# First layer's keys turned by DMA transposes with the second half's query moved ahead, and the second layer's query and key weights joined into one matrix

**Profiler page.** The page is one execution under the profiler, slowest core; times in us unless marked ns, Lnnn a source line. Parts: engine busy times, 40 slices in busy tenths (PEclk is TensorE's granted clock), DMA queues, the critical chain, the costliest instruction groups (busy, mean ns, idle before and its releaser), DMA issues.

```text
span 529.0 us, 11517 instructions
## 1 busy us (share of the span) xinstructions
PE 482.1 (91%) x4578; PEld 318.3 (60%) x4578; DVE 397.8 (75%) x868; ACT 364.3 (69%) x667; POOL 208.9 (39%) x198
## 2 busy tenths in 40 slices
PE   4989999999989999999999999998899978679996
PEld 2656566565666765566676555576577645346664
DVE  4798569998676639976896898678855586997764
ACT  3653599798878765568999656767799845355553
POOL 4898566778611125510000653011000034356564
PEclk9999989999999999999999999989999997999999
DMA  8400003222257000003100000000079100039700
GB/s 300 99 12 1 2 1 61 41 42 41 40 110 132 2 0 1 1 1 80 25 1 1 1 2 2 1 1 1 2 174 224 32 0 2 2 85 204 160 1 22
DMA packets 34566, 25.30 MB, mean 48 GB/s; under 512 B 21868, under 2 KB 27472, under 8 KB 34256
## 3 DMA queue, kind: packets, MB, share of 16 engines
q1 hardware_dynamic: 34080, 24.17, 20.4%
q10 hardware_dynamic: 432, 0.39, 0.3%
HBM read 20.43 MB, written 0.79 MB: 40 GB/s over the span
## 4 chain that ended last, share of the span: by engine, by line
PE 63%; DVE 26%; ACT 6%; issue 3%; POOL 2%; DMA 1%; POOLq 0%; ACTq 0%; DVEq 0%
PE acc L1292 6%; PE acc L1293 6%; PE acc L1294 6%; PE bk L1222 6%; PE sco L1257 5%; PE sco L1259 5%; PE sco L1258 5%; DVE p_lo L813 5%; DVE mx L817 4%; DVE mx L768 3%; ACT p_hi L598 2%; PE sco L1424 2%; PE sco L1425 2%; PE sco L1426 2%; PE bk L1436 1%
## 5 line engine op out<-in xcount | busy, mean ns | idle before, releaser
L813 DVE TENSOR_TENSOR p_lo<-p_f,p_hi 128x512 f16<-128x512 f32 x141 | 100.5, 727 | 53.1 <-ACT p_f L599 52.7
L817 DVE TENSOR_REDUCE mx<-bk 128x1 f32<-128x512 f32 (+1 forms) x156 | 96.9, 662 | 15.6 <-PE bk L1222 15.3
L414 POOL TENSOR_TENSOR p_lo<-p_f,p_hi 128x512 f16<-128x512 f32 x63 | 74.9, 1191 | 72.7 <-ACT p_f L599 72.5
L447 POOL TENSOR_TENSOR p_lo<-p_f,p_hi 128x512 f16<-128x512 f32 x42 | 48.9, 1165 | 107.1 <-ACT p_hi L661 107.1
L598 ACT ACTIVATE p_hi<-sco,ck 128x512 f16<-128x512 f32 (+1 forms) x102 | 70.8, 694 | 27.9 <-PE sco L1259 25.5
L598 ACT ACTIVATE p_hi<-sco 128x512 f16<-128x512 f32 (+1 forms) x102 | 61.0, 598 | 36.4 <-PE sco L1259 34.5
L1292 PE MATMUL acc<-h_val,p_hi 128*128 128x128 f16 (+1 forms) x408 | 74.1, 220 | 8.1 <-DVE p_lo L813 5.6
L1292 PE MATMUL acc<-c_val,p_hi 128*128 128x129 f16 (+1 forms) x408 | 75.1, 220 | 4.7 <-DVE p_lo L813 2.1
L1293 PE MATMUL acc<-c_val,p_hi 128*128 128x128 f16 (+1 forms) x408 | 75.0, 221 | 0.0
L1294 PE MATMUL acc<-c_val,p_lo 128*128 128x129 f16 (+1 forms) x408 | 74.9, 220 | 0.0
L1294 PE MATMUL acc<-h_val,p_lo 128*128 128x128 f16 (+1 forms) x408 | 74.0, 220 | 0.0
(11 more groups left out here) (277 smaller groups left out, 1251.2 us busy)
## 6 DMA issues: line engine op xcount, KB each, us to landing
ctx_nat<-in_ctx_dram SPq DMA_DIRECT2D x2, 1024.0 KB, 8.5
ctx_nat<-cw_rows SPq DMA_DIRECT2D x2, 1024.0 KB, 13.7
h_val<-cw_rows SPq DMA_DIRECT2D x2, 1024.0 KB, 14.0
ctx_nat<-cw_rows SPq DMA_DIRECT2D x2, 512.0 KB, 6.1
c_val<-cw_rows SPq DMA_DIRECT2D x2, 512.0 KB, 18.3
h_val<-cw_rows SPq DMA_DIRECT2D x2, 512.0 KB, 5.9
h_key<-cw_rows SPq DMA_DIRECT2D x2, 512.0 KB, 19.3
c_val<-cw_rows SPq DMA_DIRECT2D x4, 192.0 KB, 17.0
```

The lines of the kernel that those rows point to most:

```text
L414: nc.gpsimd.tensor_tensor(p_lo[:, c % GRP, :], p_f[:, c % GRP, :], p_hi[:, c % GRP, :], ALU.subtract).then_inc(sem("p_low_pool"), 1)
L447: nc.gpsimd.tensor_tensor(p_lo[:, s, :], p_f[:, s, :], p_hi[:, s, :], ALU.subtract).then_inc(sem("hid_lo"), 1)
L813: V.tensor_tensor(p_lo[0:n, s, :], p_f[0:n, s, :], p_hi[0:n, s, :], ALU.subtract).then_inc(sem("p_low"), 1)
L817: V.reduce_max(mx[:, j, g:g + 1], bank[:, 0:n], axis=AX.X).then_inc(sem("mx"), 1)
```

**Timings so far.**

- median of 3 runs: 529.76 us
- profiled execution: time, span: 530.75 us, 529.0 us
- PE busy: 482.1 us (91%)
- DVE busy: 397.8 us (75%)
- ACT busy: 364.3 us (69%)
- POOL busy: 208.9 us (39%)
- chain that ended last: PE 63%, DVE 26%, ACT 6%, issue 3%, POOL 2%, DMA 1%

**Task.**

```python
# layer 0 attention: plain keys and values
q = layernorm(x) @ Wq.T + bq;  k = ctx @ Wk.T + bk;  v = ctx @ Wv.T + bv
x = x + tanh(g_xattn[0]) * softmax(q @ k.T / sqrt(128)) @ v
x = x + tanh(g_ffn[0]) * gated_cell_ffn(layernorm(x))
# layer 1 attention: text and audio normed, keys masked
t = layernorm(layernorm(x), g_t, b_t);  a = layernorm(ctx, g_a, b_a)
q = t @ Wq + bq;  k = a @ Wk + bk;  v = a @ Wv + bv
w = softmax(where(mask == 0, -1e9, q @ k.T / sqrt(128)))
x = x + tanh(g_xattn[1]) * layernorm(w @ v, g_p, b_p)
x = x + tanh(g_ffn[1]) * moe(layernorm(x))
```

**Patch.**

- The turning matmuls and their copies are gone. ScalarE scales the context (`full`), GpSimd subtracts neighbouring groups (`k_f`), ScalarE rounds the differences to fp16 (`diff`), GpSimd takes the remainder (`d_lo`), and SP issues 13 + 13 DMA transposes of 128x512 fp16 (`turn_keys`). The scratch is the idle `p_f`, `p_hi` and `p_lo`.
- Three of the four context loads are issued from ScalarE's queue, and the value low parts (`low_v`) come later on GpSimd, eight of them inside phase 0.
- The second half's layer 0 query is built in the opening. The maxima of that half in phase 0 begin at tile 1, not 6.
- `joined` multiplies `Wq` and `Wk` of layer 1, gains and centring once into `m1`, and the biases into a few columns; `mid` then has one 512-column matmul where there were three, and half the one-column matmuls. The maxima of phases 1 and 2 begin at tile 22, not 24.

```diff
-        MX0, MXN = 24, 3
+        MX0, MXN = 22, 3
+        LOW_V = {4: 5, 6: 6, 11: 7, 15: 8, 22: 9, 26: 10, 29: 11, 31: 12}
...
-            if ph == 0 and 6 <= i < 43:
-                n = [2 if m > 11 and m % 2 == 0 and m < 41 else 1 for m in range(6, 43)]
+            if ph == 0 and 1 <= i < 43:
+                n = [2 if m % 4 == 3 else 1 for m in range(1, 43)]
...
+            def turn_keys(half, g):
+
+                t0, n = span(g)
+                sp.wait_ge(sem("d_lo" if half else "d_hi"), g + 1)
+                if g >= 4:
+                    sp.wait_ge(sem(f"key{half}_{g % 4}"), 16 * (g // 4))
+                sp.dma_start(c_key[:, half, t0:t0 + n, :], (d_lo if half else d_hi)[g][:, 0:n * D], transpose=True).then_inc(
+                    sem(f"key{half}_{g % 4}"), 16)
...
+            for g in range(1, NG + 1):
+                t0, n = span(g)
+                pool.wait_ge(sem("v_f"), g // 2 + 1)
+                nc.gpsimd.tensor_tensor(k_f[:, t0:t0 + n, :], v_f[:, t0:t0 + n, :], v_f[:, t0 - GRP:t0 - GRP + n, :],
+                                        ALU.subtract).then_inc(sem("k_f"), 1)
+                if g == 1:
+                    column_root(0)
+            inv_root(1)
+            for g in range(NG + 1):
+                t0, n = span(g)
+                pool.wait_ge(sem("d_hi"), g + 1)
+                if g:
+                    pool.wait_ge(sem("k_f"), g)
+                if g > 2:
+                    pool.wait_ge(sem(f"key1_{(g - 3) % 4}"), 16 * ((g - 3) // 4 + 1))
+                nc.gpsimd.tensor_tensor(d_lo[g][:, 0:n * D].rearrange("p (t d) -> p t d", t=n), (k_f if g else v_f)[:, t0:t0 + n, :],
+                                        d_hi[g][:, 0:n * D].rearrange("p (t d) -> p t d", t=n), ALU.subtract).then_inc(sem("d_lo"), 1)
...
-                pe.wait_ge(sem("ct_out"), UNITS.index(("hi", g)) + 1)
+                pe.wait_ge(sem(f"key0_{g % 4}"), 16 * (g // 4 + 1))
...
+            def joined(part):
+
+                if part == 0:
+                    pe.wait_ge(sem("in_u"), 16 * 13)
+                    pe.wait_ge(sem("in_v"), 16 * len(COLS))
+                    pe.wait_ge(sem("mx"), 4 * (NG + 1))
+                    T.transpose(b7[:, 0:D], wq1[:, :], ident[:, :])
+                    T.matmul(b7[:, D:D + 1], wraw[:, 7, :], C["L1_xattn_ln_a_b"], start=True, stop=True)
+                    T.matmul(b7[:, D + 1:D + 2], wq1[:, :], C["L1_xattn_ln_t_b"], start=True, stop=True).then_inc(sem("m1_ps"), 1)
+                    return
+                pe.wait_ge(sem("m1_sb"), part)
+                if part == 1:
+                    T.matmul(b7[:, 0:D], W["L1_xattn_Wk"], wqT, start=True, stop=True)
+                    T.matmul(b7[:, D:D + 1], wqT, UK, start=True, stop=True)
+                    T.matmul(b7[:, D + 1:D + 2], W["L1_xattn_Wk"], QB, start=True, stop=True).then_inc(sem("m1_ps"), 1)
+                else:
+                    T.matmul(b7[:, 0:D], mk1, cent[:, :], start=True, stop=True)
+                    T.matmul(b7[:, D:D + 1], ones[:, :], E1, start=True, stop=True)
+                    T.matmul(b7[:, D + 1:D + 2], cent[:, :], Z1, start=True, stop=True).then_inc(sem("m1_ps"), 1)
...
-                        if i in (1, 3, 4):
-                            query0(1, (1, 3, 4).index(i))
-                        elif i == 5:
+                        if i == 0:
+                            pe.wait_ge(sem("q_lo"), 2)
                             pe.wait_ge(sem("cq"), 2)
...
+                        elif i in (45, 48):
+                            joined(i // 48)
...
-                    T.matmul(b7[:, :], wq1[:, :], opT[:, :], start=True, stop=True).then_inc(sem("q1"), 1)
-                elif i == 19:
-                    pe.wait_ge(sem("q1_sb"), h + 1)
-                    T.matmul(b6[:, :], W["L1_xattn_Wk"], qT[:, :], start=True, stop=True).then_inc(sem("g0"), 1)
-                elif i == 21:
-                    pe.wait_ge(sem("g0_sb"), h + 1)
+                    if h == 0:
+                        pe.wait_ge(sem("m1_sb"), 3)
                     for q in range(QT):
-                        T.matmul(b7[:, q:q + 1], opT[:, q * D:(q + 1) * D], C["L1_xattn_ln_a_b"], start=True, stop=False)
-                        T.matmul(b7[:, q:q + 1], qT[:, q * D:(q + 1) * D], C["L1_xattn_bk"], start=False, stop=True)
-                    T.matmul(b6[:, :], cent[:, :], opT2[:, :], start=True, stop=True).then_inc(sem("qc"), 1)
+                        T.matmul(b7[:, q:q + 1], opT[:, q * D:(q + 1) * D], W1, start=True, stop=True)
+                    T.matmul(b6[:, :], m1, opT[:, :], start=True, stop=True).then_inc(sem("qc"), 1)
```

More of the change, by code:

```diff
@@ L119, in build @@
         k_f = h_key[:, :, :, :].rearrange("p s t d -> p (s t d)").bitcast(F32).rearrange("p (t d) -> p t d", t=NT)
-        qT = gt[:, 0, :]
+        d_hi = [p_f[:, :, :].rearrange("p g q -> p (g q)").bitcast(F16)[:, g * 512:g * 512 + 512] for g in range(8)] + [
+            p_hi[:, g, :] for g in range(GRP)] + [p_lo[:, 0, :]]
+        d_lo = [p_lo[:, 1 + g % 3, :] for g in range(NG + 1)]
+        wqT, mk1, m1 = (wraw[:, i, :] for i in range(3))
+        UK, QB, W0, W1, E1, Z1, K1, C1 = (wraw[:, 3, i:i + 1] for i in range(8))
         opT2 = gt[:, 2, :]
@@ L210, in pool_low @@
         def pool_low(c):
-            own = P0_LOW + [ph * NT + t for ph in (1, 2) for t in range(MX0 + 1, 43)]
+            own = P0_LOW + [ph * NT + t for ph in (1, 2) for t in range(MX0 + 1, MX0 + 19)]
             return c in own, sum(m <= c for m in own)
         def mx_plan(ph, i):
-            if ph == 0 and 6 <= i < 43:
-                n = [2 if m > 11 and m % 2 == 0 and m < 41 else 1 for m in range(6, 43)]
-                k = sum(n[:i - 6])
-                return k, [((k + m) % (2 * NG + 2) // 2, (k + m) // (2 * NG + 2) * 2 + (k + m) % 2) for m in range(n[i - 6])]
+            if ph == 0 and 1 <= i < 43:
+                n = [2 if m % 4 == 3 else 1 for m in range(1, 43)]
+                k = sum(n[:i - 1])
+                return k, [((k + m) % (2 * NG + 2) // 2, (k + m) // (2 * NG + 2) * 2 + (k + m) % 2) for m in range(n[i - 1])]
             if ph in (1, 2) and i >= MX0:
@@ L231, in build @@
         GROUPS = [(0, 2), (2, 5), (5, 9), (9, 13)]
[L234 to L240, removed]
         def span(g):
@@ L272, in _ @@
             sp.dma_start(C[COLS[1]], a[COLS[1]].rearrange("(d o) -> d o", o=1)).then_inc(sem("in_bk"), 16)
-            for c, (lo, hi) in enumerate(CHUNKS):
-                sp.dma_start(ctx_nat[:, lo:hi, :], cmain[:, lo:hi, :]).then_inc(sem(f"in_c{c}"), 16)
+            lo, hi = CHUNKS[0]
+            sp.dma_start(ctx_nat[:, lo:hi, :], cmain[:, lo:hi, :]).then_inc(sem("in_c0"), 16)
             sp.wait_ge(sem("clr"), 1)
@@ L280, in _ @@
             sp.dma_start(xres[:, 1], a["x"].rearrange("a (h p t) d -> (a h) p t d", p=128, t=QT)[1]).then_inc(sem("in_x1"), 16)
+            def turn_keys(half, g):
[5 more added lines that the diff above has]
+                    sem(f"key{half}_{g % 4}"), 16)
+            for g in range(4):
+                turn_keys(0, g)
             for i, n in list(enumerate(WNAMES))[1:]:
@@ L283, in _ @@
             sp.dma_start(gw[:, :], a["L1_ffn_gate_weight"]).then_inc(sem("in_w"), 16)
+            for g in range(4, 7):
+                turn_keys(0, g)
             for n in COLS[2:]:
@@ L289, in _ @@
             sp.dma_start(lt4[:, :], a["c_lt4"]).then_inc(sem("in_k"), 16)
+            for g in range(7, NG + 1):
+                turn_keys(0, g)
+            for g in range(NG + 1):
+                turn_keys(1, g)
             sp.dma_start(cent[:, :], a["c_cent"]).then_inc(sem("in_u"), 16)
@@ L363, in _, with column_root @@
             inv_root(0)
[L365 to L389, removed]
+            def column_root(c):
                 lo, hi = COLUMNS[c]
@@ L395, in column, with low_v @@
                 nc.gpsimd.tensor_tensor(ck[:, 3, lo:hi], ck[:, 2, lo:hi], mhalf[:, lo:hi], ALU.pow).then_inc(sem("k_inv"), 1)
+            def low_v(g):
+                t0, n = span(g)
+                pool.wait_ge(sem("c_hi"), g // 2 + 1)
+                nc.gpsimd.tensor_tensor(c_val[:, t0:t0 + n, C_L:C_L + D], v_f[:, t0:t0 + n, :], c_val[:, t0:t0 + n, C_F:C_F + D],
+                                        ALU.subtract).then_inc(sem("v_lo"), 1)
+            for g in range(1, NG + 1):
[6 more added lines that the diff above has]
+            inv_root(1)
+            for g in range(NG + 1):
+                t0, n = span(g)
+                pool.wait_ge(sem("d_hi"), g + 1)
[5 more added lines that the diff above has]
+                                        d_hi[g][:, 0:n * D].rearrange("p (t d) -> p t d", t=n), ALU.subtract).then_inc(sem("d_lo"), 1)
+            for g in range(4):
+                if g == 2:
+                    pool.wait_ge(sem("dg"), 1)
+                low_v(g)
+            def column(c):
+                lo, hi = COLUMNS[c]
+                if c:
+                    column_root(c)
```

(168 more changed lines are left out.)

31 lines of the change are left out of this document (8 added, 23 removed).

**Effect.** New time over old: 0.9873, so faster.

The changed kernel takes 523.68 us (median of 4 runs, 523.4 to 525.74) against 529.85 us for the kernel before beside it (529.18 to 530.19): a ratio of 0.9873, 95% interval 0.9831 to 0.9914. It is faster by 6.2 us, a little over half of the 11.3 us that were forecast, and inside the range. Ratios are formed from executions in the chip's usual state alone, so one can differ a little from the quotient of the two medians beside it.

What follows compares the result with a forecast made beforehand. VectorE's maxima bound the opening, and TensorE is 97% busy in phases 1 and 2. Terms: 1.5 + 5 - 2.5 + 6.4 = 10.4 us, perhaps 1 us more: 518.5 us, 8 in 10 between 511 and 526 us.

Steps and rivals of the forecast that it cites:

- Phases 1 and 2: TensorE 97% busy: 4.4 us from float32 matmuls, 1.8 from one-column matmuls, about 1 from waits, less 0.8 joining: 6.4 us gained.
- The joining steps: Phase 0: the first two parts of the joining cost 1.5 us; the third, in phases 1 and 2, costs 0.8 us.
- Phase 0: Loses the second half's query, 4 us, and gains 1 us from smoother maxima; 2.5 us of costs stand against that.
- GpSimd's extra pieces: Phase 0: eight more value pieces on GpSimd, about 1.2 us each, may hold up some tiles, 1 us.
- The opening: To about 49 us, bound by VectorE's maxima; 26 transposes need about 33 us of SP, ending near 44 us; 1.5 us gained.
- the run-up: Before phase 0: perhaps 1 us more gained from a shorter run-up.
- The idle time that the turning matmuls were to give back: Opening: VectorE's maxima idle 4.0 us waiting for TensorE; removing the turning matmuls pays at most that.
- The first turned keys: Opening: the first turned group, behind the context loads, may come late; no separate size given.
- The strongest other way: Opening: transposes during context streaming land far slower than 2.5 us, low parts end near 65 us, time 534 us; slower 0.08.

**Why the prediction was right about the direction, and nearly twice too large.**

**Main cause.** The time fell because the second layer's query and key weights were multiplied into one matrix, which shortens the middle of phases 1 and 2 and lets their maxima begin two tiles earlier. With that alone, keys turned by matmuls and the query where it was, the kernel took 526.25 us beside 531.38 us, a ratio of 0.9876 (0.9834 to 0.9917), against 0.9873 (0.9831 to 0.9914) for the whole change. The rest of the change nearly cancels in its two halves: phase 0 became 6.1 us shorter (93.6 to 87.5 us) and began 5.2 us later (first exponential at 59.1 instead of 53.9 us).

**Phases 1 and 2: held.** The prediction took two 512-column float32 matmuls of 1.1 us in each half, half of the one-column matmuls and some waits out of a TensorE that is 97% busy: 6.4 us less. The two phases became 5.2 us shorter, in the changed kernel and with the join alone (192.4 to 187.2 us). TensorE's busy time in them fell by 3.5 us and its idle time by 1.7 us, so less came from the work and more from the waits than the 5.4 and 1 us that were put down. The joining steps were charged 1.5 us in phase 0; that phase lasted 93.6 us with them and without them. Net, 4.9 us was forecast and 5.2 us came.

**Phase 0: right in kind, too small.** The second half's query leaving phase 0, and the maxima spread from tile 1, were put at 5 us, less 1 us for GpSimd's extra pieces. With matmul keys and the query ahead phase 0 lasted 86.3 us, 7.3 us less than with the join alone. GpSimd's eight value pieces raised its work in phase 0 from 63 to 75 us and were a rival limit, but when the phase was let start earlier, by moving small loads out of SP's queue, it lasted 85.3 us, no longer. Neither the 1 us charged for these pieces nor the 1.5 us for the joining shows.

**The opening: the step that failed.** "The 26 need about 33 us of SP, which ends near 44 us, just ahead of the last maxima", and so 1.5 us gained and 1 us in the run-up. The last transpose was issued at 59.1 us, and phase 0 started 5.2 us late. In the traces the 5.2 us fall into three: the maxima ended 1.8 us later, the shift after them took 2.6 us longer, and 0.9 us more passed up to the first exponential, which waited for GpSimd's last low part. The idle time that the turning matmuls were to give back did not come: VectorE waited 3.9 us before its maxima, against 4.0 us. A transpose was priced rightly (1.2 us to issue, 2.4 us to land); what was missed is what stands around the 26 in one queue, and what else changed in the opening:

- The sum counted transposes alone. SP also issues 22 small loads among them at nearly half a microsecond each, 14 of them in a row for 6.8 us, so its queue took 48.3 us from the first transpose to the last, where 33 us were counted. With twelve of these issued by ScalarE and two put behind the transposes, the kernel took 519.41 us, a ratio of 0.9779 (0.9723 to 0.9835), and phase 1 began 3.2 us sooner, at 143.4 instead of 146.6 us. About 0.9 us of this came while TensorE's granted clock was 0.50 in the changed kernel and 1.00 in that one, and is not separated from the queue.
- The Trainium skill, DMA: Bandwidth & Descriptors, section Issuing engines are not separate DMA queues, calls the sequencer time that several issuing engines save usually small beside the DMA itself. The trace agrees for one small load, 0.43 us to issue and 1.9 us to land; a transpose takes 1.2 and 2.4 us. What counted here was the sum in one queue: 14 such issues held the later transposes up for 6.8 us.
- The low keys go through three buffers, each free only when its transpose has landed. The last high part and the 13 low ones took 19.5 us, and 20.8 us with the small loads moved; 14 issues of 1.26 us would be 17.6 us, so by the traces this ring of buffers cost 2 to 3 us of the queue.
- The first turned keys came late, as the prediction said they may, without a figure of its own. The first context piece landed 8.2 us after its issue, and VectorE's first maximum began at 16.8 us, against 14.8 us before. This is read from the traces alone; no run undid it.
- The shift after the maxima took 4.9 us of VectorE (51.7 to 56.5 us), against 2.3 us before (49.9 to 52.2 us). GpSimd now makes low parts beside nearly all of it, where before it stood idle from 50.9 to 52.5 us. That this is the cause is read from the traces, and not shown by a run made for it. In the kernel with matmul keys and the norm on ScalarE, GpSimd's run ended at 52.5 us, within the shift, and the shift took 2.3 us.

The strongest other way, low parts ending near 65 us, was close to what the opening did (61.4 us). Its mechanism and its price, 534 us, were wrong: it took transposes that land slowly, where landing was 2.4 us, and let phase 0 start later by the whole delay. The low parts came 17 us after the 44 us of the forecast, yet the maxima and the shift held phase 0 until 56.5 us anyway.

**What stays open.** With the small loads moved, phase 0 still started at 58.1 us; the late first piece and the shift beside GpSimd are the likely rest, not separated. So is the share of TensorE's clock in the first tiles of phase 0. The stretch from phase 3 to the end varied between 186.3 and 189.1 us in kernels that do the same there.

**What to carry to other kernels.**

When work is moved from an engine to DMAs, list everything that the issuing queue holds in that stretch, with its issue times, and add the ring of buffers that feeds it; the price of one transpose does not tell when the last one is through. Try parts of a joint change by themselves: here a change of weights, worth about 5 us, could have stood alone, and the costly rebuilding of the opening added next to nothing until the small loads were moved. Where matrices meet only through a product, multiply them once and shorten the serial middle of every later phase.

**What was not expected of the hardware.**

A small VectorE operation can wait through a whole run of GpSimd operations. With the second half's norm put on VectorE beside GpSimd's subtractions, four `tensor_scalar` of 128x128 float32 took 7.38 us in all, the longest 6607 ns where the median is 340 ns. It ran from 44.73 to 51.34 us, and GpSimd's run of subtractions ended at 51.26 us. The line's durations (min/median/max) in that kernel:

```profile
L710 DVE TENSOR_SCALAR nrm<-xres,lnmv,lnrs x20: 334/340/6607, 6.7 to 361.5; 128x128 f32<-128x128 f32 x20
```

The reductions out of PSUM just before, beside the same GpSimd work, kept their 1.2 us. In the changed kernel the like shows in the shift, the small operations after the maxima, where one of 128x4 took 1084 ns instead of 170:

```profile
L962 DVE TENSOR_SCALAR small<-small x4: 170/170/1084, 53.7 to 322.4; 128x4 f32<-128x4 f32 x4
```

The Trainium skill, SBUF — State Buffer, section Who interferes with whom, has VectorE and GpSimd share a port pair that one of them holds for a whole instruction, with `tensor_scalar` among the takers and `tensor_reduce` not. The traces agree on which of these two suffers; but the `tensor_scalar` above outlasted six GpSimd instructions of about 1.15 us in a row, not one. No run takes GpSimd's work away to show the wait outright.

TensorE's granted clock in the opening fell as well. It was full (2.4 GHz) from 30 to 50 us before; it is a mixture of that and of 1.2 GHz in the changed kernel, where the turning matmuls no longer fill the gaps between the maxima (length, busy us of TensorE, weight loads, VectorE, ScalarE, GpSimd, then the clock, DMA share, GB/s; before, then changed):

```profile
30.00:40.00 10.00, 7.48 (x79) 4.99 (x78) 9.72 (x17) 4.08 (x11) 10.00 (x10) 1.00 0.01 2
40.00:50.00 10.00, 8.76 (x100) 5.89 (x98) 9.41 (x11) 3.72 (x7) 10.00 (x10) 1.00 0.00 0
...
30.00:40.00 10.00, 5.42 (x13) 0.91 (x14) 9.76 (x20) 4.93 (x8) 4.35 (x4) 0.68 0.36 61
40.00:50.00 10.00, 8.53 (x32) 3.67 (x30) 9.58 (x10) 3.64 (x9) 4.62 (x4) 0.81 0.56 90
```

The maxima's matmuls took 525 ns on average instead of 401. VectorE sat idle before its maxima for 3.9 us instead of 4.0 us from 0 to 60 us: the clock made the idle time no longer, but may have eaten what the missing turning matmuls would have given. From 58 to 60 us, at the start of phase 0, the clock of the changed kernel was at 0.50, and there the second exponential came 2.3 us after the first, against 1.5 us before.
